# Attention layer lead-in: order of the first loads and splits, and fewer identity matmuls

**Profiler page.** One profiled execution on the slowest core, in us unless ns is written; L12 is line 12 of the kernel. 1 busy time (PEld: TensorE's weight loads), 2 busy tenths in 40 slices (PEclk: granted clock), 3 DMA queues, 4 the chain that ended last, 5 costly groups with the idle time before them and its releaser, 6 DMA issues.

```text
span 237.4 us, 5519 instructions; the slowest of 8 cores (235.9 to 237.4 us)
## 1 busy us (share of the span) xinstructions
PE 231.9 (98%) x2068; PEld 184.1 (78%) x2068; DVE 207.1 (87%) x379; ACT 179.3 (76%) x329; POOL 89.7 (38%) x78
## 2 busy tenths in 40 slices
PE   7999999999999999999999999999999999999995
PEld 7887898988877887778777787778777887768873
DVE  2789972669999999999999999999999999999942
ACT  2356320578998889888898889888898889888861
POOL 1223799963197018869101295960010000100101
PEclk9999999999999999999999999999999999999999
DMA  6995599878400200020465512003000000120002
GB/s 149 265 304 143 118 263 262 193 199 212 110 3 8 84 3 0 18 75 0 157 160 142 135 37 88 3 0 133 3 0 6 0 3 0 69 66 0 3 4 66
DMA packets 11478, 20.67 MB, mean 87 GB/s; under 512 B 1974, under 2 KB 7356, under 8 KB 11452
## 3 DMA queue, kind: packets, MB, share of 16 engines
q1 hardware_dynamic: 9820, 15.61, 24.5%
q0 software_dynamic: 1632, 4.72, 6.8%
HBM read 9.31 MB, written 1.57 MB: 46 GB/s over the span
## 4 chain that ended last, share of the span: by engine, by line
PE 95%; DMA 2%; DVE 1%; issue 0%; POOL 0%; SPq 0%; DVEq 0%
PE ps_t L880 37%; PE ps_s L858 20%; PE ps_o L897 17%; PE ps_s L809 7%; PE ps_o L838 3%; PE ps_t L838 3%; PE ps_o L809 3%; DMA xb<-in_x 2%; PE ps_s L909 2%; PE ps_s L821 1%; PE ps_t L922 1%; PE ps_t L776 1%; PE ps_s L769 1%; POOL rstd L369 0%; PE ps_o L776 0%
## 5 line engine op out<-in xcount | busy, mean ns | idle before, releaser
L502 ACT ACTIVATE prob<-prob,nmax 128x1024 f32<-128x1024 f32 x96 | 110.4, 1152 | 13.4 <-DVE nmax L678 13.4
L678 DVE CUSTOM_DVE_ANT_0 prob<-ps_s,mask 128x1024 f32<-128x1024 f32 x96 | 115.1, 1218 | 0.7
L880 PEld LDWEIGHTS ps_t<-ident,prob 128*128 128x128 f32 x768 | 88.0, 140 | 19.3 <-ACT prob L502 8.6
L880 PE MATMUL ps_t<-ident,prob 128*128 128x128 f32 x768 | 100.6, 274 | 0.0
L692 DVE COPY pT<-ps_t 128x512 f32<-128x512 f32 x96 | 63.9, 685 | 9.9 <-PE ps_t L880 9.9
L858 PE MATMUL ps_s<-ks,qs 96*128 96x512 f32 x192 | 68.7, 439 | 0.5 <-issue 0.3
L514 ACT COPY pT<-ps_t 128x512 f32<-128x512 f32 x96 | 53.5, 580 | 17.7 <-PE ps_t L880 17.7
L400 POOL TENSOR_TENSOR x_res<-o_sb,x_res 128x256 f32<-128x256 f32 x11 | 8.1, 738 | 93.3 <-DVE o_sb L707 93.2
L897 PE MATMUL ps_o<-pT,v 128*32 128x256 f32 x704 | 42.5, 382 | 0.0
L897 PEld LDWEIGHTS ps_o<-pT,v 128*32 128x32 f32 x704 | 20.6, 109 | 19.2 <-DVE pT L692 4.0
L858 PEld LDWEIGHTS ps_s<-ks,qs 96*128 96x128 f32 x192 | 29.0, 190 | 3.1 <-DVE nmax L678 2.4
(11 more groups left out here) (70 smaller groups left out, 160.8 us busy)
## 6 DMA issues: line engine op xcount, KB each, us to landing
ks<-k_stage SPq DMA_DIRECT2D x36, 128.0 KB, 4.4
adj_t<-in_adj POOLq DMA_DIRECT2D x6, 512.0 KB, 4.0
qs<-xb SPq DMA_DIRECT2D x12, 192.0 KB, 3.2
qs<-xb POOLq DMA_DIRECT2D x24, 64.0 KB, 3.8
x_res<-in_x SPq DMA_DIRECT2D x4, 384.0 KB, 3.3
out<-x_res SPq DMA_DIRECT2D x3, 384.0 KB, 2.4
mask<-in_adj SPq DMA_DIRECT2D x2, 512.0 KB, 10.3
xb<-in_x SPq DMA_DIRECT2D x4, 192.0 KB, 4.0
```

The costliest lines, as they stand in the source:

```text
L502: nc.scalar.activation(p[:], p[:], ACT.Exp, bias=nmax[pair % 2][:, s, h:h + 1], scale=-1.0, accum_out=rsum[pair % 2][:, s, h:h + 1]).then_ ...
L678: nc.vector.tensor_tensor_reduce(out=prob[u % P_SLOTS][:], in0=ps_s[:, b:b + 2, :], in1=mask[t % (2 * PAIR)][:].rearrange("p (a n) -> p a ...
L880: last = nc.tensor.transpose(ps_t[T_BANK[u, half]][:, 0, P * k:P * (k + 1)], prob[u % P_SLOTS][:, cols], ident[:])
```

**Timings so far.**

- time, median of 3 runs (lowest to highest): 239.91 us (239.36 to 240.13)
- the profiled execution: its time, its span: 239.59 us, 237.4 us
- TensorE matmul busy: 231.9 us (98%)
- VectorE busy: 207.1 us (87%)
- ScalarE busy: 179.3 us (76%)
- GpSimd busy: 89.7 us (38%)
- chain that ended last, TensorE's share: 95%
- chain that ended last, share of DMA and of VectorE: 2%, 1%

**Reference program.**

```python
# x (8, 1024, 384), adj (8, 1024, 1024) mostly zero; 12 heads of 32
h = relu(layernorm(x))
q, k, v = heads(h @ Wq + bq), heads(h @ Wk + bk), heads(h @ Wv + bv)
scores = q @ k.T / sqrt(32) + beta * adj
scores = where(adj > 0, scores, -9e15)
out = x + merge_heads(softmax(scores) @ v)
```

**Modification.** The load of the first third of the key weights is issued ahead of the load of tile 3. ScalarE splits this third before tile 0, and the first third of the query weights before tile 2. VectorE takes the statistics of tile 2 between the moments of tiles 0 and 1 and their normalising; the statistics of tile 3 and the moments of tiles 2 and 3 follow the normalising as before. After tile 1 TensorE runs two identity matmuls, not seven.

```diff
--- before.py
+++ after.py
@@ -66,7 +66,7 @@
 EARLY_BLOCKS = BLOCKS - KC
 STD_TILES = ((0, 2), (2, TPH), (TPH, NT))
 WARM_UP = 12
-WARM_AFTER = (0, 7)
+WARM_AFTER = (0, 2)
 X_TILES = ((0, 1), (1, 2), (2, 3), (3, TPH), (TPH, 6), (6, NT))
 DMA = 16
 STACKED = DMA * len(TERMS)
@@ -292,9 +292,11 @@
                 cols = slice(P * W_PIECES[n][0], P * W_PIECES[n][1])
                 sp.dma_start(w_raw[i][:, :, cols], src.rearrange("(c p) n -> p c n", p=P)[:, :, cols]).then_inc(ld, DMA)
 
-            for i in range(4):
-                load_x(i)
+            load_x(0)
+            load_x(1)
+            load_x(2)
             load_w(0, Wk, wk_ld[0], 0)
+            load_x(3)
             load_w(1, Wq, wq_ld[0], 0)
             for i, src in enumerate((bk, bq)):
                 sp.dma_start(b_rows[KC * i:KC * (i + 1), :], src.rearrange("(c p) -> c p", p=P)).then_inc(b_ld, DMA)
@@ -461,12 +463,12 @@
                 nc.scalar.activation(stage(s, c, 0).bitcast(f32r), kq_bank(m), ACT.Identity,
                                      bias=(b_k if s < Q0 else nbq)[:, c:c + 1]).then_inc(kq_hi, 1)
 
+            split_wk(0)
             split_h(0)
             split_h(1)
-            split_wk(0)
+            split_wq(0)
             split_h(2)
             split_h(3)
-            split_wq(0)
             stage_high(0)
             split_wk(1)
             stage_high(1)
@@ -618,13 +620,14 @@
                                                ALU.mult, ALU.add).then_inc(m_done, 1)
 
 
-            for i in range(2):
-                for t in range(*STD_TILES[i]):
-                    statistics(t)
-                moments(i)
-                if i == 0:
-                    normalise(0)
-                    normalise(1)
+            statistics(0)
+            statistics(1)
+            moments(0)
+            statistics(2)
+            normalise(0)
+            normalise(1)
+            statistics(3)
+            moments(1)
             split_h(0)
             split_h(1)
             normalise(2)
```

**After the run.** Change in run time: +0.33%.

The change makes the kernel slower: 240.42 us median of 22 executions (239.69 to 242.15) against 239.92 us for the kernel before (239.30 to 240.77, 22 executions), ratio 1.0033 with a 95% interval of 1.0021 to 1.0045. The means are 240.64 and 239.86 us.

The account below looks back on a forecast made before the run. The prediction took TensorE to set the lead-in's end, in step with VectorE; VectorE's 0.5 us, less 0 to 0.2 for ScalarE's start, was to carry through: 239.91 - 0.5 = 239.4 us, range 238.7 to 240.1.

Parts of the forecast that it names:

- the gain itself: Lead-in up to the scores: VectorE's 0.5 us less 0 to 0.2 for ScalarE's start, not the 1.11 us.
- The activations slip by at most 0.2 us: ScalarE, lead-in: with key weights split first, ready by about 8.2 to 8.4 us, tiles 0 and 1 start at most 0.2 later.
- 7.5 to 7.9 was estimated: Landing in us of the key weights' load, one load earlier in the queue, against about 8.1 before.
- The low parts come about 0.5 us earlier: VectorE, tiles 0 and 1: low parts, made from 9.11 to 10.12 us before, and all VectorE work behind them, 0.5 us earlier.
- One statistic ... now fills VectorE's wait for the reciprocal root: VectorE, before normalising tiles 0 and 1: one statistic, half of 1.01 us, moves into the wait for the root.
- At most 1.11 us leave the chain: TensorE after tile 1: two identity matmuls keep 0.45 of 1.56 us; first projection could begin at 8.93 instead of 10.04 us.
- The fall to the slower pace: TensorE, fewer fillers and short waits: 0.229 us per record against 0.111 for some 3 us of work, about 242.5 us; slower 0.11.
- I expect it to carry to the end: TensorE has almost no gap down to the scores, so the lead-in gain reaches the end: 239.91 - 0.5 = 239.4 us.

**Why the prediction was wrong.**

The main cause of the slower time: the change puts work that waits for a late load at the head of two engines' lists, in front of the two parts of tiles 0 and 1 that TensorE needs next. With both of these waits undone and everything else of the change kept, the kernel took 239.16 us against 239.27 for the kernel before, ratio 0.9997 (0.9982 to 1.0012). With only the key weights split ahead of tiles 0 and 1 the kernel before took 240.02 against 239.27 us, ratio 1.0034 (1.0021 to 1.0047). With only the load of tile 3 moved behind the key weights it took 239.95 against 239.49 us; there the ratio's interval holds 1 (0.9992 to 1.0026), but the mean span of the cores rose from 236.74 to 237.24 us.

The step of the prediction that failed is the gain itself, 0.5 us on VectorE less at most 0.2 us on ScalarE. It put the waits of the two statistics for their loads at nothing, and it measured the wait for the key weights against one late core.

- **"The activations slip by at most 0.2 us."** ScalarE was to split the key weights first and still start the high parts of tiles 0 and 1 nearly on time. The weights landed about as estimated (their split began between 7.07 and 8.08 us on the eight cores; 7.5 to 7.9 was estimated). What failed is the other side of the subtraction. The rows came from the slowest core, where the load of tile 1 was late and the high parts started at 8.19 us; on that core they slipped by only 0.10 us. The median of the eight cores was 7.39 us; with the change it was 8.20, a slip of 0.8 us.
- **"The low parts come about 0.5 us earlier."** They came 0.48 us later on that core (9.59 instead of 9.11 us), and 1.12 us later in the median. The prediction moved the key weights one place up in the queue and never moved tile 3 one place down. Its statistic, which had started without a wait, now waited for its load by 0.68 to 1.98 us on the eight cores, in front of the low parts. The Trainium skill, "DMA: Bandwidth & Descriptors", section "Queues, rings and completion order", says that on each DMA engine the descriptors of a queue are taken in ring order. The traces agree: with the key weights issued first, their split began at 7.78 us and the statistic of tile 3 at 8.52 us in the median of the changed kernel's cores; with tile 3 issued first and the rest of the change kept, 8.22 and 7.52 us.
- **"One statistic ... now fills VectorE's wait for the reciprocal root."** It did not only fill it. In the changed kernel the statistic of tile 2 waited for its own load on six of the eight cores, and on five of them the normalising began 0.37 to 1.61 us after the reciprocal root was there; in the kernel before it followed within 0.04 us on every core. Core 1 of the changed kernel shows the most:

```profile
4.85 0.72 POOL L371 TENSOR_TENSOR rstd<-veps,expo 128x2 f32<-128x2 f32 x1 [3.34 <-DVE veps L574]
...
6.71 0.56 DVE L566 BATCH_NORM_STATS2 stats<-xb 128x6 f32<-128x384 f32 x1 [1.94 <-DMA xb<-in_x]
...
7.18 0.85 DVE L580 TENSOR_SCALAR xb<-xb,mv,rstd 128x384 f32<-128x384 f32 x2
```

With the other two waits undone the normalising still began 0.28 to 0.73 us late on six cores, and the low parts came 0.28 us earlier in the median (8.01 instead of 8.29 us), not 0.5. There this third wait cost no time that shows; what it adds to the other two was not measured by itself.
- **"At most 1.11 us leave the chain."** Seven identity matmuls did leave the chain, but a wait took their place: with two of them in the kernel before and nothing else changed, TensorE idled 0.53 to 1.11 us ahead of the first key product, for the split of the key weights. In the median that product began 0.43 us earlier, the first query projection 0.29 us and the first scores 0.10 us, and the time was 239.57 us against 239.49.
- **The fall to the slower pace**, named as the way to lose, with 242.5 us, did happen: in 13 of 22 executions some core's mean clock was 0.993 or lower. Those 13 have a median of 240.93 us, the other nine 240.15, the kernel before 239.92; only two came near the price named (242.15 and 242.11). In the profiled execution, of 242.15 us, TensorE of one core idled 1.12 and then 0.92 us, and its granted clock was 0.50, the level of 1.2 GHz, from 11 to 17 us. This is a second term on top of the waits, not a rival to them: with the seven fillers back in the changed kernel one core in 88 fell, and the time was still 240.14 against 239.49 us, ratio 1.0021 (1.0003 to 1.0040). With two fillers and without the two waits one in 96 fell. So falls were frequent only with both, two fillers and late work ahead of ready work. The Trainium skill, "TensorE: Matmul & The Clock Gate", section "Loop structure matters more than you think", warns of matmuls with a long wait for a DMA between them, which then run at the lower clock. That core shows it with short waits, about 1 us each, for ScalarE and VectorE, whose work stood behind a late load.
- **"I expect it to carry to the end."** For the delay this was right: the first query projection starts 1.0 us later in the median of the cores (14.01 instead of 13.00 us), the first scores 1.15 us later, and the median span of the cores rises from 236.6 to 237.6 us. For a gain it was not: without both waits the query projection started at 12.78 us, 0.2 us ahead of the kernel before, but the first scores came at 39.47 instead of 39.18 us. On six of its cores TensorE idled 0.17 to 0.98 us right before them, against three cores and 0.23 to 0.35 us in the kernel before; on core 1 the chain has this gap:

```profile
39.27 0.98 issue
40.24 0.70 PE ps_s L859 x2
```

The first scores also wait for the restacked keys and queries. That these ended the gap is argued from the code; the profile names no releaser. So even the well-ordered part of the change had little to win in these runs.

How the loss divides between the waits and the fallen clock stays open. Among the changed kernel's own executions the nine without a fall have a mean 0.29 us above the kernel before, and all 22 one of 0.78. With the fillers back, in another set of runs, the waits alone gave a ratio of 1.0021, against 1.0033 for the whole change. By these two measures the waits alone are between a third and two thirds, with wide intervals. The cores that did not fall point to more: on average they were about 1 us longer in the changed kernel (237.58 against 236.5 us), but for the kernel before that mean rests on one execution.

**What to carry to other kernels.**

Where engines work through lists in order, an instruction is moved forward only as far as its input's load allows, on every core and not only on the core of the profile; whatever moves up in a queue of loads moves something else down, and the consumer of that one is to be looked up too. Reordering work into an idle stretch is free only if the work itself would not wait there. Dropping five of seven fillers on TensorE changed nothing by itself here (ratio 1.0001, 0.9982 to 1.0021), and together with late work at the head of two lists it let the clock fall on 11% of the core records; so look at the granted clock of all cores over many executions before dropping any.

**What was not expected of the hardware.**

- One fall of the clock makes the time of the whole chip. A core with a mean clock of 0.993 or lower spanned 238.9 us on average (19 records), the others 237.6; with eight cores, 11% of the core records were enough to touch 13 of 22 executions.
- The length of an idle stretch on TensorE does not tell by itself whether the clock falls. In the kernel before with the load of tile 3 moved back, one core had a wait of 1.36 us behind seven fillers, and no core of 96 fell. With two fillers in the kernel before and a wait of 0.5 to 1.1 us, one of 96 fell; in the change, with two waits of 0.2 to 1.1 us on each core, 19 of 176; in the change with tile 3 loaded first again, where seven of the eight profiled cores had a single wait of 0.4 to 1.9 us behind the fillers, 10 of 96. One core of the changed kernel idled 1.12, 0.32 and 1.01 us without a fall. What suffices stays open.
- The arrival of the same load varies between the cores of one execution: the statistic of tile 3, which waited for it on each core, started between 7.82 and 8.96 us in the changed kernel.
